# Softmax sums a unit ahead of the normalising, and the attention's output bias as a matmul

**Trace summary.** How to read it: one execution, slowest core, us unless ns; L and a number is a source line. 1 busy time by engine, 2 the same in 40 slices (tenths; PEclk the granted TensorE clock), 3 DMA queues, 4 the chain that set the end, 5 groups by cost and what they waited for, 6 DMA issues and landing times.

```text
span 837.2 us, 10768 instructions
## 1 busy us (share of the span) xinstructions
PE 685.7 (82%) x3380; PEld 383.8 (46%) x3380; DVE 562.3 (67%) x1710; ACT 303.7 (36%) x654; POOL 390.7 (47%) x450
## 2 busy tenths in 40 slices
PE   4879788629899999989897769687696999999971
PEld 3435445524354545444575334232442464657651
DVE  4758876484984848342688799896665595744266
ACT  1555555302738383711224355464011311031210
POOL 4779766035887878742121566877000120212020
PEclk9979978658999999989998789798696999999986
DMA  8920011111222222123970000200100000000003
GB/s 219 390 79 1 1 42 46 60 37 67 76 77 76 77 76 83 70 77 101 334 269 2 1 1 1 101 2 1 50 1 0 1 0 0 2 0 1 1 0 100
DMA packets 33087, 52.77 MB, mean 63 GB/s; under 512 B 8718, under 2 KB 21582, under 8 KB 32776
## 3 DMA queue, kind: packets, MB, share of 16 engines
q1 hardware_dynamic: 28040, 36.75, 12.9%
q0 software_dynamic: 4992, 15.34, 5.4%
HBM read 36.61 MB, written 15.47 MB: 62 GB/s over the span
## 4 chain that ended last, share of the span: by engine, by line
PE 45%; DVE 27%; POOL 9%; ACT 7%; issue 6%; DMA 4%; POOLq 1%; SPq 0%; DVEq 0%; ACTq 0%
PE ps L470 42%; DVE arena L2015 4%; DVE arena L1521 4%; DVE arena L2012 3%; POOL arena L1351 3%; POOL arena L1357 2%; DMA arena<-scr_g 2%; DVE arena L1527 2%; ACT L1147 1%; ACT arena L990 1%; DVE kp L1521 1%; DVE arena L1624 1%; DVE arena L1873 1%; DVE X L1527 1%; ACT L1161 1%
## 5 line engine op out<-in xcount | busy, mean ns | idle before, releaser
L470 PE MATMUL ps<-arena 64*32 64x32 f32 (+10 forms) x2344 | 497.1, 402 | 25.3 <-DVE arena L1810 8.7
L470 PEld LDWEIGHTS ps<-arena 64*32 64x32 f32 (+7 forms) x2344 | 234.3, 155 | 219.4 <-issue 170.7
L990 ACT ACTIVATE arena<-ps 128x512 f32<-128x512 f32 (+4 forms) x252 | 121.4, 493 | 284.4 <-PE ps L470 136.3
L331 POOL TENSOR_SCALAR rstd<-mv 128x1 f32<-128x1 f32 (+2 forms) x30 | 13.7, 458 | 242.3 <-DVE mv L325 191.1
L1873 DVE TENSOR_TENSOR arena<-ps,arena 128x512 f32<-128x512 f32 x39 | 26.9, 689 | 83.6 <-ACT arena L1147 76.5
L1400 POOL DMA_INDIRECT scr_g<-arena,destU x39 | 49.7, 1274 | 43.6 <-DVE arena L1873 34.8
L1391 POOL DMA_INDIRECT arena<-scr_z,idsU x39 | 49.0, 1257 | 22.7 <-PE ps L706 10.9
L2015 DVE MATCH_REPLACE8 arena<-arena 128x77 f32<-128x77 f32 x256 | 54.1, 221 | 0.0
L1147 ACT ACTIVATE arena<-ps 128x512 f32<-128x512 f32 x39 | 23.3, 598 | 81.8 <-PE ps L470 81.5
L1351 POOL TENSOR_TENSOR arena<-arena 128x616 f32<-128x616 f32 x32 | 40.3, 1259 | 24.2 <-DVE arena L1626 22.6
L1284 ACT ACTIVATE arena<-ps,b1p 128x512 f32<-128x512 f32 x32 | 22.0, 687 | 74.7 <-PE ps L470 74.7
(11 more groups left out here) (203 smaller groups left out, 1020.0 us busy)
## 6 DMA issues: line engine op xcount, KB each, us to landing
arena<-in_w1t SPq DMA_DIRECT2D x8, 1024.0 KB, 14.2
arena<-scr_g SPq DMA_DIRECT2D x8, 1024.0 KB, 8.5
X<-in_x SPq DMA_DIRECT2D x2, 1024.0 KB, 5.9
scr_z<-arena SPq DMA_DIRECT2D x4, 512.0 KB, 2.9
arena<-in_c_dftf SPq DMA_DIRECT2D x1, 2048.0 KB, 15.8
arena<-in_L_xattn_W SPq DMA_DIRECT2D x2, 1024.0 KB, 6.3
out<-X SPq DMA_DIRECT2D x16, 128.0 KB, 1.8
scr_k<-arena SPq DMA_DIRECT2D x4, 256.0 KB, 5.3
```

What stands on the lines that cost most here:

```text
L470: return pe.matmul(o, l, r, start=first, stop=final)
L990: return a.activation(o, i, ACT.Copy)
```

**Old kernel.**

| | us |
|---|---|
| median of 3 runs (lowest, highest) | 830.08 (827.86, 830.58) |
| profiled execution, span | 837.2 |
| busy in the span: TensorE matmul, VectorE, GpSimd, ScalarE | 685.7, 562.3, 390.7, 303.7 |
| mean granted clock of TensorE, share of full | 0.897 |

**Task.**

```python
x = x + _L0_xattn_ref(_layernorm(x), ctx_768, Wq, bq, Wkv, bkv, Wo, bo)

def _L0_xattn_ref(x, y, Wq, bq, Wkv, bkv, Wo, bo):
    q = (einsum('bld,ed->ble', x, Wq) + bq).reshape(b, l, 16, 16)
    kv = (einsum('bmc,ec->bme', y, Wkv) + bkv).reshape(b, 77, 16, 32)
    k, v = kv[..., :16], kv[..., 16:]
    att = softmax(einsum('blhd,bmhd->blmh', q, k) * 0.25, axis=2)   # over the 77 keys
    out = einsum('blmh,bmhd->blhd', att, v).reshape(b, l, 256)
    return einsum('bld,ed->ble', out, Wo) + bo
```

**Patch.** GpSimd's loop adds the halves of unit u first and then normalises unit u-1. The halves have two buffers, the second in the free end of `kp`; from the third unit on GpSimd waits until VectorE has summed the unit that used the buffer. GpSimd no longer adds the output bias. The bias is loaded as one more row above the 8 rows of b1 in each of the three parts, and is split with them; b1's split moves to units 5, 7 and 10. Each projection starts with a bf16 matmul of 73 rows and 256 columns, whose weights are 1 at the three bias rows and 0 elsewhere, broadcast to 128 columns. The waits on the bias adds go, and the expert rows' numbers shift by one.

```diff
@@ -51,7 +51,7 @@
 LAG = 3
 PBUF, LATE = LAG + 1, LAG - 2
 SCAT = 4
-BROWS = 2 * 32 + NE
+BROWS = 2 * 32 + 1 + NE
 HUGE = 1.0e30
 TAKEN = -3.0e38
 ROUND = 1.5 * 2.0 ** 23
@@ -115,8 +115,8 @@
         b1 = sb("b1", [P, HID1 // P])
         gb_ffn = sb("gb_ffn", [P, 2, KD])
         wx = sb("wx", [P, KD, D + NE])
-        rows = sb("rows", [P, 9, D])
-        BO0, BOF, GNI, BNI, GNO, BNO, B2, DSKIP, BEXP = range(9)
+        rows = sb("rows", [P, 8, D])
+        BOF, GNI, BNI, GNO, BNO, B2, DSKIP, BEXP = range(8)
         mgate = sb("mgate", [P, 1])
         b1p = sb("b1p", [P, HID1 // P])
         tmask8, vmask8 = sb("tmask8", [P, NT], U8), sb("vmask8", [P, NB, S2], U8)
@@ -150,7 +150,7 @@
         PT, OT = ra.take(2, NCH, BLK), ra.take(2, BLK)
         mxA, smA, nmr = ra.take(PBUF, HG), ra.take(PBUF, HG), ra.take(2 * TB)
         H2 = S2 // 2
-        hsum = ra.take(HG, H2 + 1)
+        hsum0 = ra.take(HG, H2 + 1)
         kvT = OT.rearrange("p g n -> p (g n)")[:, 0:4 * NB * S2].rearrange("p (a b n) -> p a b n", a=2, b=2)
 
         w1all = Region(ARENA - KD * NE * 2 * HID0).take(KD, NE, 2 * HID0)
@@ -205,6 +205,7 @@
         b1r = sb("b1r", [BROWS, 2 * HID0], BF16)
         picked = sb("picked", [BROWS, ST], BF16)
         erow = sb("erow", [BROWS, 1])
+        borow = sb("borow", [BROWS, 1], BF16)
         onerow = onesb[0:1, :]
         iota, pcol = sb("iota", [P, P]), sb("pcol", [P, 1])
 
@@ -217,6 +218,7 @@
 
         b1s = [kp[:, 8 * i:8 * i + 8, :].rearrange("p a b -> p (a b)") for i in range(2)]
         kpf = kp[:].rearrange("p a b -> p (a b)")
+        hsum = (hsum0, kpf[:, 16 * P:16 * P + HG * (H2 + 1)].rearrange("p (h k) -> p h k", h=HG))
         tmpD = kpf[:, 0:2 * 4 * D].rearrange("p (i m n) -> p i m n", i=2, m=4)
         Yt = kpf[:, 0:TB * D].rearrange("p (t n) -> p t n", t=TB)
         oE = kpf[:, TB * D:(TB + 2) * D].rearrange("p (t n) -> p t n", t=2)
@@ -367,8 +369,9 @@
 
             sp.wait_ge(s["b1_zero"], 1)
             for i in range(3):
-                load(sp, b1s[0][32 * i:32 * i + NE, :], d["b1e"], "b1_in")
-            for i, name in enumerate(("L0_xattn_bo", "L0_ffn_bo", "L1_xattn_g_norm_in", "L1_xattn_b_norm_in",
+                load(sp, b1s[0][32 * i + 1:32 * i + 1 + NE, :], d["b1e"], "b1_in")
+                load(sp, b1s[0][32 * i:32 * i + 1, 0:D], d["L0_xattn_bo"].rearrange("(o d) -> o d", o=1), "b1_in")
+            for i, name in enumerate(("L0_ffn_bo", "L1_xattn_g_norm_in", "L1_xattn_b_norm_in",
                                       "L1_xattn_g_norm_out", "L1_xattn_b_norm_out", "L1_xattn_b2",
                                       "L1_xattn_D_skip", "L1_ffn_b_expert")):
                 load(sp, rows[:, i, :], prow(name), "rows_in")
@@ -421,7 +424,7 @@
                 for j in range(4):
                     sp.dma_start(scr_k.rearrange("(a b) n -> a b n", b=R)[:, :, j * NS:(j + 1) * NS],
                                  KT[32 * j:32 * j + 32, :, :]).then_inc(s["k_out"], 16)
-                sp.wait_ge(s["xbA"], 2 * NT)
+                sp.wait_ge(s["xbA"], NT)
                 for i in range(2):
                     sp.wait_ge(s[f"gs{i}"], 16 * ((ST + 1 - i) // 2))
 
@@ -548,11 +551,13 @@
 
             def project(j, pair):
 
+                pe.wait_ge(s["b1r_ready"], 3)
                 pe.wait_ge(s["oT_sb"], 2 * j + 2)
                 for t in (2 * pair, 2 * pair + 1):
+                    o = ps[:, 6 + pair, (t % 2) * D:(t % 2) * D + D]
+                    mm(o, borow[:].broadcast_to([BROWS, P]), b1r[:, 0:D], True, False)
                     for g in range(2):
-                        ins = mm(ps[:, 6 + pair, (t % 2) * D:(t % 2) * D + D], OT[:, g, t * P:(t + 1) * P], wo0[:, g, :],
-                                 g == 0, g == 1)
+                        ins = mm(o, OT[:, g, t * P:(t + 1) * P], wo0[:, g, :], False, g == 1)
                 ins.then_inc(s["oA_ps"], 1)
 
             def turn_zB(i, pair, at):
@@ -1305,6 +1310,10 @@
             own.done(p.memset(ones[:], 1.0))
             own.done(p.memset(onesb[:], 1.0))
             own.done(p.memset(halfpi[:], math.pi / 2))
+            own.done(p.memset(borow[:], 0.0))
+            own.settle()
+            for i in range(3):
+                own.done(p.memset(borow[32 * i:32 * i + 1, :], 1.0))
             own.settle()
 
             def ln_shift(at, stats, count, signal):
@@ -1328,11 +1337,6 @@
                     ln_rstd(p, own, 4, TB + 4 * j, "lnB_stats", j + 1, "lnB_rstd")
                 else:
                     ln_shift(TB + 4 * j, "lnB_stats", j + 1, "lnB_rstd")
-
-            def bias_A(T):
-
-                p.wait_ge(s["zA_ready"], T + 1)
-                p.tensor_tensor(X[:, T, :], X[:, T, :], rows[:, BO0, :], ALU.add).then_inc(s["xbA"], 1)
 
             rstd_A(0)
             rstd_A(1)
@@ -1344,35 +1348,27 @@
                                     kvT[:, i, g, b * S2:(b + 1) * S2].unsqueeze(1).broadcast_to([P, HG, S2]),
                                     mask16[:].unsqueeze(2).broadcast_to([P, HG, S2]), ALU.mult).then_inc(s["vblk_ready"], 1)
             for S in range(NU + 1):
-                if S:
-                    u = S - 1
-                    p.wait_ge(s["probs_sum"], u + 1)
-                    pv = Pb[:, u % PBUF, :].rearrange("p (h k) -> p h k", h=HG)
-                    p.tensor_tensor(pv, pv, smA[:, u % PBUF, :].unsqueeze(2).broadcast_to([P, HG, S2]), ALU.mult)\
-                        .then_inc(s["probs_norm"], 1)
                 if S < NU:
                     p.wait_ge(s["probs_exp"], S + 1)
-                    pv = Pb[:, S % PBUF, :].rearrange("p (h k) -> p h k", h=HG)
-                    p.tensor_copy(hsum[:, :, H2:H2 + 1], pv[:, :, H2:H2 + 1]).then_inc(s["half_ready"], 1)
-                    p.tensor_tensor(hsum[:, :, 0:H2], pv[:, :, 0:H2], pv[:, :, H2 + 1:S2], ALU.add).then_inc(s["half_ready"], 1)
+                    if S >= 2:
+                        p.wait_ge(s["probs_sum"], S - 1)
+                    pv, hs = Pb[:, S % PBUF, :].rearrange("p (h k) -> p h k", h=HG), hsum[S % 2]
+                    p.tensor_copy(hs[:, :, H2:H2 + 1], pv[:, :, H2:H2 + 1]).then_inc(s["half_ready"], 1)
+                    p.tensor_tensor(hs[:, :, 0:H2], pv[:, :, 0:H2], pv[:, :, H2 + 1:S2], ALU.add).then_inc(s["half_ready"], 1)
                 if S == 0:
                     continue
-                if u == 0:
-                    p.wait_ge(s["rows_in"], 16 * 9)
-                if u < 5:
-                    bias_A(u)
-                elif u == 5:
-                    rstd_A(2)
-                elif u < 9:
-                    bias_A(u - 1)
-                elif u == 9:
-                    rstd_A(3)
-                elif u < 18:
-                    bias_A(u - 2)
+                u = S - 1
+                p.wait_ge(s["probs_sum"], u + 1)
+                pv = Pb[:, u % PBUF, :].rearrange("p (h k) -> p h k", h=HG)
+                p.tensor_tensor(pv, pv, smA[:, u % PBUF, :].unsqueeze(2).broadcast_to([P, HG, S2]), ALU.mult)\
+                    .then_inc(s["probs_norm"], 1)
+                if u in (5, 9):
+                    rstd_A(2 + u // 9)
                 if u in (16, 24) and "B" in stages:
                     rstd_B(u // 8 - 2)
             if "B" in stages:
                 rstd_B(2)
+            p.wait_ge(s["rows_in"], 16 * 8)
             stage_end("gpsimd", p)
             if "B" in stages:
                 rstd_B(3)
@@ -1407,7 +1403,7 @@
                         if T == 0:
                             p.wait_ge(s["cw_ready"], 1)
                         else:
-                            p.wait_ge(s["xbA"], NT + T)
+                            p.wait_ge(s["xbA"], T)
                         own.done(p.tensor_scalar(bof[:, T % 2, :], rows[:, BOF, :], cw[:, NSEL, T:T + 1], None, ALU.mult))
                         own.settle()
                         p.tensor_tensor(X[:, T, :], X[:, T, :], bof[:, T % 2, :], ALU.add).then_inc(s["xbA"], 1)
@@ -1585,13 +1581,12 @@
 
                 n = 4 * j + 2 * pair
                 v.wait_ge(s["oA_ps"], 2 * j + pair + 1)
-                v.wait_ge(s["xbA"], n + 2)
                 v.tensor_tensor(X[:, n:n + 2, :], X[:, n:n + 2, :], bank(6 + pair).rearrange("p (t n) -> p t n", t=2), ALU.add)\
                     .then_inc(s["xA_done"], 1)
 
             def split_bias(i):
 
-                v.wait_ge(s["b1_in"], 48)
+                v.wait_ge(s["b1_in"], 16 * 6)
                 x, rest = b1s[i % 2], b1s[(i + 1) % 2]
                 if i == 1:
                     own.done(v.tensor_copy(b1r[32:64, :], x[32:64, :]))
@@ -1621,7 +1616,7 @@
 
             def total(u):
                 v.wait_ge(s["half_ready"], 2 * u + 2)
-                own.done(v.tensor_reduce(smA[:, u % PBUF, :], hsum, AX, ALU.add))
+                own.done(v.tensor_reduce(smA[:, u % PBUF, :], hsum[u % 2], AX, ALU.add))
                 own.settle()
                 v.reciprocal(smA[:, u % PBUF, :], smA[:, u % PBUF, :]).then_inc(s["probs_sum"], 1)
 
@@ -1644,8 +1639,8 @@
```

(6 more changed lines are left out.)

**Outcome.** The edit hardly moved the run time (-0.38%).

The changed kernel took 824.17 us (median of 20 runs, 821.41 to 830.12), the kernel before, run again on the same chips, 827.39 us (20 runs, 824.27 to 832.90): a ratio of 0.9962, with a 95% interval of 0.9943 to 0.9980. That is 3.2 us faster, between 1.7 and 4.7 us; forecast were 9 us. The two profiled executions differ by much more, 837.2 and 819.6 us. Single executions scatter by some 9 us, so spans of single traces are not compared here, only their stretches.

What follows compares the result with a forecast made beforehand. With the GpSimd-VectorE loop cut, TensorE was taken to bound the first attention. 10 us of idle time plus 2 us of clock minus 3 us of bias matmuls made 9 us gained: 821 us, range 813 to 828.

Steps and rivals of the forecast that it cites:

- The loop between GpSimd and VectorE: First attention: this loop paces most units, 2.98 us from one normalisation to the next, and the change cuts it.
- Two thirds of TensorE's idle time back, 10 us: First attention, 23 to 134 us: of TensorE's 15.3 us idle, about two thirds is won back, 10 us.
- The clock, 2 us: First attention: fewer pauses may lift TensorE's mean clock of 0.91 a little, worth 2 us.
- The split "moved earlier, not removed": First attention: VectorE's bias split stays, only earlier, among the reasons only two thirds of the idle time returns; no own cost.
- The bias matmuls, 3 us: First attention's projections: the added bias matmuls cost TensorE some 0.2 us each, 3 us in all.
- The gain passes the barrier: End of first attention: the stage ends in a barrier of all engines, so its gain of 9 us reaches the end.
- The strongest way to slower: First attention: normalising comes about 1 us later; TensorE waits, bias matmuls take 6.3 us, giving 836 us; slower 0.06.

**Why the prediction was right in direction and wrong in size.**

**The outcome.** The change made the kernel 3.2 us faster (827.39 to 824.17 us, interval 1.7 to 4.7), a third of the 9 us forecast, though within the range of 813 to 828 us; as the kernel before, at 827.39 us, lies in that range too, this says little. The main cause of the small gain is that GpSimd's new order was worth about half of what was forecast, and that the other half of the change takes much of that back. The new order alone made the whole kernel 6.3 us faster (828.15 to 821.88 us, ratio 0.9924, interval 0.9895 to 0.9954), where 12 us were forecast for it (10 from idle time, 2 from the clock). With the bias by TensorE and the earlier split of b1 added, the same kernel took 827.99 us on the same chip, 6.1 us more; by the ratio of the first comparison (0.9962) it is 3.1 us. Forecast were 3 us, all for the bias matmuls. The second half isn't a loss by itself: with the old order put back into the changed kernel it took 826.29 us, not more than the 828.15 us of the kernel before. The two halves work against each other. In traces, the new order alone took 27.5 us for the first nine units, and the whole change 33.0 and 35.1 us, as much as the kernel before (33.1).

**The loop between GpSimd and VectorE.** The prediction said that this loop, 2.98 us from one normalisation to the next, paces most of the stage. That step failed for most of the stage. With the loop cut, GpSimd's normalisation no longer waited for VectorE at all (24.2 us of idle time before, none after), and yet the eight units in the middle, in which 2.98 us had been read, took 25.4 us before, 25.7 us with the change and 24.9 us with the new order alone. TensorE was busy for 24.2 of the 25.4 us: the loop and TensorE ran at almost the same pace, and the chain of waits named only the one that came last. Where the loop did count was the start: the third and the seventh gap between VectorE's maxima fell from 2.97 to 2.17 and 2.12 us, and the first nine units took 27.5 us in two traces of the new order alone, against 30.7 to 33.1 us in three of the old order. The granted clock doesn't explain that by itself: it was 1.00 and 0.94 in the two, with the same 27.5 us, and 0.85, 0.94 and 0.95 in the three.

**Two thirds of TensorE's idle time back, 10 us.** The size was near what the new order alone brought to the first attention (7.7 us when both kernels end at its barrier, 164.77 to 157.09 us, though 3.1 us against the fastest run before, 160.16 us), but this step failed too: little of the idle time came back. From the first unit to the last TensorE was idle for 15.5 us of 111.2 us before, and for 16.8 us of 100.1 us with the new order alone. Its busy time, which the prediction took for a floor, fell from 95.7 to 83.3 us, with the granted clock at 0.91 and 1.00 (513 and 505 matmuls are in the two records). In the traces of the kernels that end at the barrier it fell from 91.1 to 86.6 us, at 0.95 and 0.97, and the idle time from 18.5 to 15.0 us. The time was won in the first nine units and in the units in which VectorE split b1, not in the steady part.

**The clock, 2 us.** In this stage it may have been worth more: TensorE's busy time fell by 12.4 and 4.5 us in the two pairs of traces, with the clock 0.09 and 0.02 higher, but no run separates the one from the other. Over the whole kernel it didn't rise: the median granted clock of the runs on one chip was 0.906 before, 0.905 with the new order alone and 0.902 with the whole change.

**The split "moved earlier, not removed".** The prediction gave its new place no price, and this step failed too: here the two halves collide. In units 17 to 23, where VectorE had split b1 before, its leaving won 8.4 us (30.3 to 21.9 us; the new order alone had won 3.9 of them, 30.3 to 26.4). In units 5 and 7, where it now stands, the first part held VectorE for 2.5 us, and the next unit's maximum came 2.6 us later than with the new order alone. GpSimd's normalisation beside VectorE's subtraction stretched from 1.23 to 2.19 us, and the power that ScalarE waits for from 1.04 to 1.97 us. TensorE then stood still for 4.16 us instead of 3.05, and its next four query matmuls took 3.21 us in place of 1.88. So against the new order alone the changed kernel lost 5.4 to 7.6 us in the first nine units and won 4.5 to 6.0 us in units 17 to 23. The Trainium skill, SBUF — State Buffer, section "Who interferes with whom", says that a VectorE instruction with two inputs in SBUF contends with a GpSimd instruction that reads SBUF; these subtractions have two such inputs, and the trace agrees: the normalisation, begun 1.12 us before the subtraction ended (40.51 and 41.63 us), took 2.19 us, nearly those 1.12 us and its own 1.23. The query matmuls ran at a granted clock of 0.56 behind the pause of 4.16 us, mostly the lower of the two levels of 1.2 and 2.4 GHz, and at 1.00 behind the pause of 3.05 us. The pause's length doesn't decide by itself, as in the kernel before they ran at 0.50 behind 2.62 us. TensorE: Matmul & The Clock Gate, also of the Trainium skill, says in Part 1: "the default state is throttled, and activity releases the throttle"; the trace agrees, as the eight units after it, with TensorE busy for 23.7 of 25.7 us, ran at 1.00 again. No run moved the split by itself, so its share in the 6.1 us against the bias matmuls' share is read from traces and not from a run. In the traces the two stretches together leave a loss of about 1 us, and at the stage's barrier the two kernels were 1.1 us apart (157.09 and 158.17 us), so where most of the 6.1 us goes is open.

**The bias matmuls, 3 us.** About right or too high: a unit with a projection starts 3.37 us after the one before (transposes at 68.92 and 72.29 us), against 3.14 us in the trace before (71.20 and 74.34), 0.23 us more for two tiles and 1.8 us for all sixteen. The eight units in the middle, with four of the tiles, took 0.8 us more than with the new order alone (25.7 against 24.9 us), which would be about 3 us for sixteen. A bias matmul was busy for 275 ns, not 0.2 us.

**The gain passes the barrier.** For the new order alone it does: 7.7 us at the barrier, 6.3 at the end. For the whole change 6.6 us at the first barrier (164.77 to 158.17 us) and 5.8 us at the next one, behind the experts and the second attention's scores (594.22 to 588.38 us), stood against 3.2 us at the end, and 0.2 us in a second comparison (828.15 to 827.99 us, interval of the ratio 0.9962 to 1.0018). Where those 3 to 6 us go is open. Behind the second attention's scores five traces agree to 0.2 us (263.4 to 263.6 us); in the experts before that they differ by up to 9 us (from 190 to 199 us between the first and the last scatter). But that is as much from one execution to the next as from one kernel to the other, and the traced execution of the kernel before, of 837.2 us, was longer than any of its timed ones.

**The strongest way to slower**, late normalisations that TensorE waits for, came in small. Its transposes waited for GpSimd's normalisation for 4.4 us in five places before, for 6.7 us in six with the whole change, and for 8.6 us in nine with the new order alone. The longest of these waits, 2.89 us, stands where VectorE's split slows GpSimd. That is 2 to 4 us more waiting, not enough to make the kernel slower.

**What to carry to other kernels.**

When two engines pace a stretch within a few per cent of each other, the chain of waits names the later one; count what the next engine has free in that very stretch, unit by unit, before a gain is credited. An engine's busy time is no floor where its clock can change: TensorE's fell from 95.7 to 83.3 us here while its idle time hardly changed (15.5 and 16.8 us). Time two halves of a change apart: here each alone brought the stage to the same 157 to 158.5 us, and together they were worth less at the end (0.2 and 3.2 us in two comparisons) than the better one alone (6.3 us). Work that is moved needs a price at its new place, on its own engine and on the neighbouring one.

**What was not expected of the hardware.**

In the changed kernel GpSimd's normalisation of 616 columns began 1.12 us before the end of VectorE's two-input subtraction over 73 rows and 1024 columns and took 2.19 us instead of 1.23. GpSimd's power over 4 columns began 1.08 us before the end of such a subtraction over only 9 rows and took 1.97 us instead of 1.04. Both came out about 0.95 us longer, with 73 rows as with 9. In both the subtraction had begun first. Where GpSimd began first, it was the subtraction that came out longer. The one over 73 rows took 1.89 us, begun 0.01 us behind GpSimd's sum of the halves (39.74 and 39.73 us), which kept its 0.82 us. And in the trace of the changed kernel with the old order a normalisation that began 0.01 us ahead of a subtraction over 9 rows (48.95 and 48.96 us) kept its 1.21 us, and the subtraction took 2.27 us instead of 1.22. A cast on VectorE can do the same as a subtraction: beside one, a step of GpSimd over 4 columns took 0.67 us instead of 0.23 in each of four traces.

The scatter of the whole kernel, some 9 us between executions, went along with TensorE's granted clock, without a run that shows which causes which: in 24 runs of the kernel before, on one chip, the mean clock was between 0.898 and 0.915, and the two slowest (832.28 us) had 0.898, the two fastest (824.55 and 824.69 us) 0.911 and 0.909.
